# The order of the two arms of a data-dependent branch on TensorE

### What does this kernel compute?

```python
neigh = jax.ops.segment_sum(h[src], dst, num_segments=n) * inv_deg
h = h @ Ws_self[l] + neigh @ Ws_neigh[l] + bs[l]
...
agg = jax.ops.segment_sum(vals[:, None] * x[col], row, num_segments=N)
return jax.nn.relu(agg @ weight)
```

### Which lines change?

The condition is turned about and the arms change places, in both stages. No engine instruction of either arm is changed.

```diff
 def by_counts(c, pe, program):
 
     many = pe.value_load(c.many[0:1, 0:1], min_val=0, max_val=1)
-    with pe.If(many > 0):
+    with pe.If(many < 1):
+        program(False)
+    with pe.Else():
         program(True)
-    with pe.Else():
-        program(False)
```

### Where does the old version spend its time?

The page is one execution under the profiler, slowest core; times in us unless marked ns, Lnnn a source line. Parts: engine busy times, 40 slices in busy tenths (PEclk is TensorE's granted clock), DMA queues, the critical chain, the costliest instruction groups (busy, mean ns, idle before and its releaser), DMA issues. The chain is left out here.

```text
span 1738.6 us, 21365 instructions
## 1 busy us (share of the span) xinstructions
PE 1529.9 (88%) x7082; PEld 1224.0 (70%) x7082; DVE 855.7 (49%) x1577; ACT 564.7 (32%) x1088; POOL 459.4 (26%) x464
## 2 busy tenths in 40 slices
PE   3778789879999996996899898999997999789678
PEld 1434588759999775774677674888896887477567
DVE  8889555554322236225546541454446160665543
ACT  4830221421111201443564551423233231243331
POOL 5999000311110101232212210312113100144541
PEclk9999899989999998996999899999998999899879
DMA  2032300320010003008020002401001000134666
GB/s 67 12 71 41 96 25 1 101 93 25 3 53 1 0 1 107 25 1 215 3 74 1 25 1 62 109 36 41 9 1 57 1 26 1 50 89 142 125 136 143
DMA packets 88627, 89.91 MB, mean 52 GB/s; under 512 B 47104, under 2 KB 59266, under 8 KB 88403
## 3 DMA queue, kind: packets, MB, share of 16 engines
q1 hardware_dynamic: 81168, 80.42, 16.1%
q0 software_dynamic: 7360, 8.17, 3.0%
HBM read 53.84 MB, written 30.77 MB: 49 GB/s over the span
## 5 line engine op out<-in xcount | busy, mean ns | idle before, releaser
L1696 PE MATMUL ps<-mix_split,mix_hid 128*125 128x512 f32 (+1 forms) x780 | 193.3, 408 | 10.2 <-issue 5.6
L1696 PE MATMUL ps<-graph_w,graph_xt 128*125 128x512 f32 x720 | 176.8, 404 | 16.8 <-issue 12.3
L1696 PEld LDWEIGHTS ps<-mix_split,mix_hid 128*125 128x125 f32 (+1 forms) x780 | 150.6, 194 | 48.1 <-issue 6.2
L1696 PEld LDWEIGHTS ps<-graph_w,graph_xt 128*125 128x125 f32 x720 | 136.0, 190 | 51.4 <-issue 12.5
L237 POOL TENSOR_SCALAR local_hot<-iota,lcol 125x125 bf16<-125x125 int16 x228 | 153.5, 693 | 17.6 <-POOLq L124 17.6
L254 DVE TENSOR_SCALAR code_hot<-iota,gcol 125x500 bf16<-125x500 int16 x450 | 144.7, 395 | 21.4 <-PE ps L281 21.0
L1696 PE MATMUL ps<-mix_y,mix_split 128*128 128x416 f32 (+1 forms) x792 | 152.5, 352 | 1.3 <-ACT routed_spare L2302 1.3
L1696 PEld LDWEIGHTS ps<-mix_y,mix_split 128*128 128x128 f32 x792 | 148.3, 188 | 4.0 <-ACT routed_spare L2302 1.6
L1504 PE MATMUL ps<-attention_probs,attention_v 125*128 125x250 f32 (+3 forms) x352 | 132.1, 459 | 0.5
L281 PE MATMUL ps<-code_hot,local_hot 125*125 125x500 bf16 x450 | 116.6, 400 | 5.2 <-DVE code_hot L254 4.2
L1557 ACT ACTIVATE attention_probs<-ps 125x250 f32<-125x250 f32 (+3 forms) x176 | 74.1, 431 | 99.5 <-PE ps L1490 54.2
(11 more groups left out here) (399 smaller groups left out, 2487.5 us busy)
## 6 DMA issues: line engine op xcount, KB each, us to landing
mix_raw<-in_L_ffn_W SPq DMA_DIRECT2D x16, 512.0 KB
mix_raw<-in_L_ffn_w SPq DMA_DIRECT2D x16, 512.0 KB, 5.3
adj<-counts SPq DMA_DIRECT2D x25, 218.8 KB
adj<-turned_counts SPq DMA_DIRECT2D x1, 5468.8 KB
sorted_rows<-attention_empty SPq DMA_DIRECT2D x10, 521.0 KB, 7.4
routed_taken<-sorted_rows SPq DMA_DIRECT2D x5, 1042.0 KB, 5.2
turned_counts<-graph_other SPq DMA_DIRECT2D x20, 218.8 KB
first_nat<-in_L_gnn_Ws_neigh SPq DMA_DIRECT2D x3, 1024.0 KB
```

The source lines that it names most:

```text
L1696: ins = nc.tensor.matmul(ps, l, r, start=(k == 0), stop=(k == len(pairs) - 1))
```

### What were the times without the change?

| what | value |
|---|---|
| time, median of 3 runs | 1738.76 us (1737.9 to 1740.13) |
| profiled execution, its own time | 1740.4 us |
| profiled execution, span | 1738.6 us |
| TensorE matmul busy | 1529.9 us (88%) |
| VectorE, ScalarE, GpSimd busy | 855.7, 564.7, 459.4 us |
| TensorE waits put down to "issue" ahead of L1696 | 22.5 us in 5 waits, longest 12.3 us |
| matmuls of the graph product (L832) | 480 with adj and graph_u, 200 with graph_u and adj, 220 in layer 1 |
| instruction queue q8 | 62 packets, 1.02 MB |
| granted TensorE clock, mean | 0.95 |

### What was predicted before the run?

TensorE, 88% busy, was taken as the bound, with both jumps on its path. The terms -6 - 0.5 + 2 = -4.5 us gave 1734.3 us, range 1731.0 to 1738.5.

### What happened to the run time?

The kernel needs nearly the same time, 0.43% less.

| | before | after |
|---|---|---|
| device time, median of 10 runs | 1738.49 us (1734.67 to 1741.73) | 1730.86 us (1726.2 to 1735.09) |
| ratio | | 0.9957, 95% interval 0.9942 to 0.9972 |
| profiled execution, its own time (span) | 1740.4 us (1738.6) | 1735.09 us (1733.3) |
| VectorE let in to TensorE's start, graph stage | 7.28 us | 0.85 us |
| longest wait of TensorE put down to "issue" ahead of L1696 | 12.3 us | 5.0 us |

A forecast was written before the change was run, and what follows sets the result against it.

The forecast's parts named there:

- first step: Graph stage's start: with the small arm first, TensorE starts at about 358.5 us instead of 364.73, 6 us less.
- second step: Start of layer 1's graph product: at most 1 us of the 1.11 us gap to be won, counted as 0.5 us less.
- third step: End of layer 1's graph product: the new jump over the exact arm shows part of its 2.5 us fetch, 2 us more.
- hidden jump at the graph stage's end: Graph stage's end: about 2.5 us of fetch for the new jump is hidden, as VectorE works on after TensorE stops.
- rival way to a slower kernel: Wait at 357 to 364 us is stage entry and register load; new jumps cost some 4 us: 1742.8 us; slower 0.06.

### Why the time fell by more than was forecast

**Main cause.** In the kernel before, TensorE had to jump over the unused exact arm at the start of the graph stage and stood still for the fetch of the instructions behind it: it began 7.28 us after VectorE had been let into the stage, and 0.85 us after with the small arm first. These 6.43 us lie wholly on the path, since the stage's time is TensorE's: from entry to the last product it fell from 315.76 to 308.53 us. With layer 1's branch alone turned the wait stayed, at 7.23 us, and with the graph stage's alone turned it was 0.84 us.

**The first step, 6 us less at the graph stage's start, was right.** The forecast had TensorE start 1.05 us after VectorE; it was 0.85. The reading behind it, that the fetch of the far arm stood behind a 1 MB weight load, was right in kind, but the load is the smaller part: with that load held back, in the old order, TensorE began 4.56 us after VectorE, and the instruction packet moved 1.7 us after the entry and not 4.9. So 2.7 of the 6.4 us were the load's and 3.7 the fetch's own. The Trainium skill, in "Runtime: NRT & Kernel Launch", section "Instruction fetch mechanics", has the sequencer fetch its stream in blocks of 16 KiB by a DMA queue of its own; the profile agrees, with 62 packets and 1.02 MB on the instruction queue, 16.4 KB each. A step that the forecast lacked: TensorE's matmuls of the stage took 0.80 us less, at a granted clock of 0.99 against 0.98, that is with less time at 1.2 and more at 2.4 GHz. The difference lies behind the wait: the first matmuls ran at half clock for some 4.7 us before and 3.0 us after.

**The second step, 0.5 us less at the start of layer 1's graph product, was too small.** It was taken to be bounded by an eviction (the copy of a finished result out of PSUM) that ended 0.44 us ahead of the product. But the whole gap of 1.11 us went, and the product now starts while the last pair of results is still evicted. The row named that eviction as the releaser, but it was merely the last event ahead of the start; with the old order in layer 1 an instruction packet moved 2.5 us ahead of the product, and with the new one none moves there.

**The third step failed: a visible cost of 2 us for the new jump at the end of layer 1's graph product.** Nothing showed: the transposes still follow the last product without a gap. The jump does cost: with TensorE made to wait for its last product first, the gap was 3.56 us, against 0.45 us with the same wait in the old order. But TensorE's instruction stream ran ahead of its matmuls there. The packet of the jump's target moved 3.3 us before the last product's end, and 1.1 us after the end with the wait, so the jump was reached some 4.4 us early, and 3.1 us of fetch were hidden. The forecast took 2.5 us as the fetch's size, which was near, but hid only a part. The reason could be read from the kernel before: the same fetch at layer 1's start, 2.5 us from the packet to the first product, had already shown as a gap of just 1.11 us. The Trainium skill, in "Advanced Engine Details and Errata", section "Engine Queue Depths", gives TensorE a queue of 64 instructions. The trace fits this without testing its size: in 4.8 us the last product runs 20 weight loads and 20 matmuls, so 4.4 us ahead are about 37 instructions. The same page's "Control Flow Timing" gives about 51 ns for an unconditional branch and 108 ns for a compare and branch; with the fetch behind it such a jump cost 3.1 and 3.7 us here, and the measurement decides.

**The hidden jump at the graph stage's end was right**: TensorE's idle stretch from its last product there up to attention's first transpose is 10.15 us before and after, ended by VectorE. The new fetch is to be seen: two instruction packets move 3.4 and 0.4 us before that last product ends, and none did before.

**The sum.** Forecast were 6 + 0.5 - 2 = 4.5 us less and 1734.3 us. Measured was 1730.86 us, at the range's lower end of 1731.0; the ratio of 0.9957, taken of the 1738.76 us that were known at the forecast, gives 1731.3. At equal clock (a fit over 50 runs) it is 7.5 us less, against 6.43 + 1.11 = 7.54 us from the two starts, or 8.34 us with the 0.80 us of the matmuls. That the first two agree so closely may be in part chance, as the halves below agree less well. The error is nearly all the 2 us of the third step, with 0.6 of the second and 0.4 of the first. The rival way to a slower kernel, that the wait was the entry into the stage and the load of the register for the branch, is refuted by the 0.85 us, in which both still lie.

**What stays open.** At equal clock turning the graph stage's branch alone gave 4.2 us (standard error 0.5) and layer 1's alone 1.6 (0.6), together 5.7 and not 7.5. The first is less than its trace shows (6.4 at the start alone), the second leans on a correction for the clock of 3.9 us. No further place was found in the traces that would take the missing 1.8 us (standard error 0.8).

### What carries over to other kernels?

Put the arm that is taken in front, where its code follows the branch. The jump then falls at the arm's end, where TensorE here reached it 4.4 us ahead of its matmuls and hid 3.1 us of fetch, and not at a stage's entry behind a barrier, where nothing is queued to run meanwhile. A wait that the profile puts down to "issue" at the start of a stage is to be laid beside the packets of the instruction queue and whatever transfer runs at that time. If the far jump must stay, keep large loads from being issued in the same moment: holding one back by some microseconds let TensorE start 2.7 us earlier here, in one trace, without touching the branch.

### What did the runs show of the hardware that was not expected?

- A taken jump over a large arm cost 3.1 us (layer 1's end, after a forced drain) and 3.7 us (the graph stage's entry, with nothing else on the DMA engines). From the instruction packet to the first matmul it took 2.4 to 2.9 us in four places: 362.3 to 364.73 and 1410.6 to 1413.16 in the kernel before, 359.6 to 362.46 with the load held back, and 1467.7 to 1470.17 in the changed kernel with the forced drain.
- A packet of the instruction queue waited behind a 1 MB load of the data queue: it moved 4.9 us after the entry, against 1.7 us without the load.
- TensorE's stream reached a jump 4.4 us before the last matmul ahead of it had ended (its packet moved 3.3 us before that end, and 1.1 us after it where the stream had to wait for the end).
- At the graph stage's start, behind an idle wait of 12.3 us, TensorE's matmuls ran for some 4.7 us at a granted clock of 0.50 (1.2 GHz), and behind one of 5.5 us for some 3.0 us at 0.51; then both were at 1.00. The 1.7 us more at half rate before make some 0.8 us, what the stage's matmuls took longer.
- The mean granted clock of single runs of one program ranged from 0.944 to 0.955, at 1.09 us for each 0.001. That is as large as the effect studied here: with layer 1's branch alone turned the measured ratio was 0.9965, and about 0.9991 at equal clock.
